# Layer 0 of a cross network on Trainium2: one tile of squares apart, and other loads for the field rows

## Chip, cores, metric

One core of one Trainium2 chip runs the kernel. The metric is the device time of one execution in microseconds (us). Engines: TensorE (PE; its weight loads are shown as PEld), VectorE (DVE), ScalarE (ACT), GpSimd (POOL) and SyncE (SP), which here only issues DMAs.

## What is computed

A recommendation model for a batch of 512. Each sample has 32 fields; a look-up in 32 tables gives 16 numbers per field. A compressed interaction network of three layers follows, then a small MLP.

```python
e = jnp.stack([tbl_f[ids[:, f]] for f in range(32)], axis=1)       # (512, 32, 16)
x0 = h = e
for i in range(3):                                                  # W0 (128, 32*32), W1 and W2 (128, 32*64)
    z = (x0[:, :, None, :] * h[:, None, :, :]).reshape(B, F * G, E)
    y = relu(einsum('oc,bce->boe', W[i], z) + b[i][None, :, None])
    x_keep, h = (y[:, :64, :], y[:, 64:, :]) if i != 2 else (y, y)
    xs.append(x_keep)
z = concatenate(xs, axis=1).sum(axis=2)                             # (512, 256)
h = maximum(concatenate([z, dense_ctx], 1) @ W_top1 + b_top1, 0)
h = maximum(h @ W_top2 + b_top2, 0)
return h @ W_top3
```

In layer 0 both factors are the fields themselves, so a pair (a, b) and a pair (b, a) have one product, and the 1024 products are 496 of different fields and 32 squares.

## The kernel before

The batch is cut into 16 chunks of 32 samples; with 16 numbers per field a chunk has 512 columns. Partitions hold pairs of fields. A chunk's looked-up rows (`emb`) are stored several times to DRAM (`scratch`, 144 rows of 512 numbers, which hold the fields in blocks of 16 in the order `BLOCKS`). From there `x_rot` is loaded: partition p of its tile t is scratch row p + t, 16 tiles of 128 x 512 (L329, two loads a chunk: tiles 0 to 5, 1536 KB, and 6 to 15, 2560 KB). `x_still` is one tile of 128 rows, four loads of 32 rows that follow each other (`load_still`, L301). A product of an x_rot tile with x_still, or with a layer's output h, gives 128 pairs.

Layer 0 has five such tiles: two groups of two (VectorE L480, TensorE L717, a fp32 matmul being two instructions in the profile) and a fifth alone: VectorE L486 multiplies x_rot's tile 4 with x_near into x_still, TensorE L721 multiplies it in fp32 with w0_sb's fifth tile. x_near is a copy of x_still in PSUM, made by ScalarE (`bring_near`, L632). Layers 1 and 2 have eight groups of two tiles each, made by VectorE (L500). Their kinds stand in `KINDS`. P goes to TensorE in fp32 (L745). S and D are split: ScalarE rounds the product to fp32r (L624, `high`), then GpSimd (S, L416) or VectorE (D, L508) subtracts it from the product (`low`), and TensorE makes three fp32r passes for each tile (L755 to L757). The weights of the split groups were split once at the start (L583, L456).

The work is software-pipelined in 17 steps. Step s does layer 1 of chunk s, layer 0 of chunk s + 1 and layer 2 of chunk s - 1, on TensorE in this order, the groups in the order of `USE`. Each engine runs its own list, and semaphores join them; the order in each list is that of the code. ScalarE in a step: roundings of layer 1, with `bring_near` for chunk s + 1 behind the third of them, then `keep` of layer 1, roundings of layer 2 with layer 0's `hand_on` (L593, relu into h) and `keep` before the fourth, `hand_on` of layer 1, three roundings of the next step's layer 1, and `keep` of layer 2, which waits for all of layer 2 on TensorE. The fifth group's rounding comes behind that, at the beginning of the next step. In step 1 `hand_on(0, 1)` and `keep(0, 1)` stand between `bring_near` and the fourth rounding. GpSimd in a step: four low_S of layer 1, the eight look-ups of chunk s + 2 (L406; steps 1 to 13 only, as chunks 0 to 2 are looked up ahead), three low_S of layer 2. SyncE in a step: it waits for the look-ups to land, issues three stores (L309), waits until these have landed, issues the four loads of x_still and the two of x_rot. In the start, stores and x_still loads of chunk 0 are shared between SyncE's and ScalarE's queue, and the rest of x_rot of chunk 0 is issued only when x_still and the first tiles have landed. PSUM: `side` holds layer 0's sum, layer 1's sum, x_near and h[0].

## Time and profile before

| what | value |
|---|---|
| median of 3 runs | 511.91 us (511.68 to 512.85) |
| profiled execution | 512.9 us |
| its span, first to last instruction | 511.1 us |
| mean granted TensorE clock | 0.994 |
| busy: TensorE | 482.7 us, 94% |
| busy: VectorE | 439.0 us, 86% |
| busy: GpSimd | 393.4 us, 77% |
| busy: ScalarE | 274.5 us, 54% |
| steady step (13 of them between 76.9 and 441 us) | 28.07 us |
| until the steady part begins | 76.9 us |

Busy time is a share over the whole span; what a stage waits for is read in the rows below. Matmuls are pipelined and overlap in the timeline, so their starts tell more than their durations. In the timeline a line with a count merges instructions that follow each other. DMA issues show the time of issue; the landing has its own row.

### The profile page before, as it was taken

The numbers are of one execution on the slowest core, as the hardware profiler recorded it, in microseconds if no ns is written. First come the engines' busy times: TensorE is split into PE (matmuls) and PEld (weight loads), VectorE is DVE, ScalarE is ACT, GpSimd is POOL, SyncE is SP. The second block draws the span as 40 slices with busy tenths as digits, with TensorE's granted clock in tenths as the row PEclk, the third lists the DMA queues.
The fourth block names the chain that finished last, engine by engine and source line by source line (L and its number), as shares of the span: only waits on it lengthen the run. The fifth ranks groups of instructions, "written<-read, shape, count | busy, mean of one in ns | idle before, by whom it ended". The sixth has DMA issues, their size and how long they took to land.

```text
span 511.1 us, 5457 instructions
## 1 busy us (share of the span) xinstructions
PE 482.7 (94%) x1632; PEld 304.8 (60%) x1632; DVE 439.0 (86%) x407; ACT 274.5 (54%) x315; POOL 393.4 (77%) x260
## 2 busy tenths in 40 slices
PE   0598899999999999999999999999999999999997
PEld 0135556666575656566665756565666657566656
DVE  0366998999999999999999999999999999996650
ACT  2043756474747566564747485665647474854431
POOL 6886688897988888888989888888889895573430
PEclk9999999999999999999999999999999999999997
DMA  6578717354271818072543618180725436110000
GB/s 225 159 276 331 306 61 269 111 187 189 67 310 29 348 28 344 10 282 94 193 183 99 276 47 329 28 341 18 279 94 198 180 122 252 62 53 0 1 1 0
DMA packets 24243, 81.56 MB, mean 160 GB/s; under 512 B 4961, under 2 KB 16865, under 8 KB 20130
## 3 DMA queue, kind: packets, MB, share of 16 engines
q1 hardware_dynamic: 19762, 80.01, 41.0%
q0 software_dynamic: 4096, 1.06, 2.1%
q10 hardware_dynamic: 368, 0.30, 0.2%
q8 instruction: 8, 0.13, 0.1%
q14 instruction: 9, 0.07, 0.0%
HBM read 76.62 MB, written 4.72 MB: 159 GB/s over the span
## 4 chain that ended last, share of the span: by engine, by line
PE 86%; POOL 4%; DVE 3%; DMA 2%; issue 2%; ACT 2%; ACTq 0%; DVEq 0%
PE y L745 16%; PE side L717 10%; PE side L745 9%; PE side L755 8%; PE side L757 8%; PE side L756 7%; PE y L755 7%; PE y L757 7%; PE y L756 7%; POOL emb L406 3%; PE side L721 3%; PE side L818 2%; POOL low_S L416 1%; DVE rough L500 1%; DMA x_still<-scratch 1%
## 5 line engine op out<-in xcount | busy, mean ns | idle before, releaser
L416 POOL TENSOR_TENSOR low_S<-rough,high_S 128x1024 fp32r<-128x1024 f32 x112 | 265.8, 2399 | 61.5 <-ACT high_S L624 61.2
L406 POOL DMA_INDIRECT emb<-in_tables,rows_sb x128 | 124.6, 973 | 36.7 <-issue 34.4
L624 ACT ACTIVATE high_S<-rough 128x1024 fp32r<-128x1024 f32 x112 | 118.4, 1058 | 53.6 <-DVE rough L500 52.7
L508 DVE TENSOR_TENSOR low_D<-rough_d,high_D 128x1024 fp32r<-128x1024 f32 x64 | 78.3, 1223 | 24.2 <-ACT high_D L624 23.7
L745 PE MATMUL y<-prod,wp_sb 128*128 128x512 f32 x200 | 94.0, 592 | 0.5 <-DVE prod L500 0.5
L500 DVE TENSOR_TENSOR rough<-x_rot,side 128x1024 f32<-128x1024 f32 x64 | 77.6, 1213 | 8.6 <-ACT side L593 8.6
L624 ACT ACTIVATE high_D<-rough_d 128x1024 fp32r<-128x1024 f32 x64 | 65.7, 1027 | 30.3 <-PE side L757 18.5
L593 ACT ACTIVATE kept<-side,cb_sb 64x512 f32<-64x512 f32 x31 | 21.2, 683 | 84.2 <-PE side L757 83.7
L755 PE MATMUL side<-high_S,w_high 128*128 128x512 f32 x120 | 58.9, 490 | 1.9 <-POOL low_S L416 1.8
L717 PE MATMUL side<-prod,w_sb 128*128 128x512 f32 x128 | 57.7, 593 | 2.9 <-DVE prod L480 2.9
L745 PEld LDWEIGHTS y<-prod,wp_sb 128*128 128x128 f32 x200 | 37.7, 189 | 35.6 <-issue 33.0
L500 DVE TENSOR_TENSOR rough<-x_rot,h 128x1024 f32<-128x1024 f32 x48 | 58.2, 1212 | 0.2
L500 DVE TENSOR_TENSOR prod<-x_rot,h 128x1024 f32<-128x1024 f32 x48 | 58.2, 1212 | 0.0
L745 PE MATMUL side<-prod,wp_sb 128*128 128x512 f32 x120 | 56.3, 591 | 0.0
L755 PE MATMUL y<-high_S,w_high 128*128 128x512 f32 x104 | 48.0, 462 | 1.5 <-POOL low_S L416 1.5
L757 PE MATMUL side<-high_S,w_low 128*128 128x512 f32 x120 | 47.1, 392 | 0.0
L756 PE MATMUL side<-low_S,w_high 128*128 128x512 f32 x120 | 46.8, 390 | 0.0
L717 PEld LDWEIGHTS side<-prod,w_sb 128*128 128x128 f32 x128 | 24.0, 189 | 28.5 <-issue 24.9
L757 PE MATMUL y<-high_S,w_low 128*128 128x512 f32 x104 | 40.9, 393 | 0.0
L756 PE MATMUL y<-low_S,w_high 128*128 128x512 f32 x104 | 40.5, 390 | 0.0
L755 PE MATMUL y<-high_D,w_high 128*128 128x512 f32 x68 | 39.7, 584 | 0.5 <-DVE low_D L508 0.5
L500 DVE TENSOR_TENSOR rough_d<-x_rot,side 128x1024 f32<-128x1024 f32 x32 | 39.1, 1223 | 0.0
(68 smaller groups left out, 651.7 us busy)
## 6 DMA issues: line engine op xcount, KB each, us to landing
x_rot<-scratch SPq DMA_DIRECT2D x15, 2560.0 KB, 12.0
x_rot<-scratch SPq DMA_DIRECT2D x15, 1536.0 KB, 6.2
x_still<-scratch SPq DMA_DIRECT2D x61, 64.0 KB, 1.8
scratch<-emb SPq DMA_DIRECT2D x16, 192.0 KB, 2.0
emb<-in_tables,rows_sb POOLq DMA_INDIRECT x128, 2.3
x_rot<-scratch SPq DMA_DIRECT2D x1, 2048.0 KB, 8.8
x_rot<-scratch SPq DMA_DIRECT2D x2, 768.0 KB, 5.4
x_rot<-in_w_split SPq DMA_DIRECT2D x1, 1408.0 KB, 8.7
```

What stands on the lines that cost most here:

```text
L406: nc.gpsimd.indirect_dma_start(out=emb[:, k, j, :], out_offset=None, in_=tables, in_offset=bass.IndirectOffsetOnAxis(ap=rows_sb[:, k, j:j ...
L416: nc.gpsimd.tensor_tensor(low["S"][:, at, :, :], rough[:, slot("rough S", k, layer, g), :, :], high["S"][:, at, :, :].bitcast(F32), ALU.su ...
L500: nc.vector.tensor_tensor(dst, x_rot[:, (k - layer) % SLOTS, GT * g:GT * g + GT, :], twice(h[layer][:, :]), ALU.mult).then_inc(s_made[laye ...
L508: nc.vector.tensor_tensor(low["D"][:, at, :, :], rough_d[:, :, :], high["D"][:, at, :, :].bitcast(F32), ALU.subtract).then_inc(s_low["D"][ ...
L593: return nc.scalar.activation(dst, bank(c, layer)[part, :], ACT.Relu, bias=cb_sb[part, layer:layer + 1])
L624: nc.scalar.activation(high[kind][:, slot(f"parts {kind}", k, layer, g), :, :], src, ACT.Copy).then_inc(s_high[layer], 1)
L717: mm = nc.tensor.matmul(y[0][:, :], w0_sb[:, GT * g + t, :], prod[:, slot("P", k - 1, -1, g), t, :], start=g == 0 and t == 0, stop=False)
L721: nc.tensor.matmul(y[0][:, :], w0_sb[:, T0, :], x_still[:, k % SLOTS, :], start=False, stop=True).then_inc(s_used[-1], 1)
L745: mm = nc.tensor.matmul(total, wp_sb[:, OF["P"].index((l, g)), t, :], prod[:, slot("P", k, l, g), t, :], start=start and t == 0, stop=stop ...
L755: nc.tensor.matmul(total, w_hi, hi, start=start and t == 0, stop=False)
L756: nc.tensor.matmul(total, w_hi, lo, start=False, stop=False)
L757: mm = nc.tensor.matmul(total, w_lo, hi, start=False, stop=stop and t == GT - 1)
```

## The change

Layer 0's pairs of different fields are laid out in four tiles, x_rot's tiles 1 to 4, and the 32 squares in a tile of their own. Tile 0 holds the fields so that all 32 stand in rows 32 to 63 and again in 96 to 127, and half of them each in the first 16 rows of the other two quarters. ScalarE squares tile 0 into x_near (when VectorE has made the four products) and rounds it into `sq_parts`; VectorE puts the rest, square minus rounded square, into rows 32 to 63 (`square_low`, behind the second group of layer 2). `w_sq` holds the rounded weights in rows 32 to 63 and 96 to 127 and the weights' rest in the other rows, so that one fp32r matmul of 128 rows stands for the three passes. It takes the place of L721; L486 is gone. For the new order of the fields the scratch has other blocks and one row more in front, the three stores are cut otherwise (the same 576 rows of 512 bytes), and each of the four x_still loads reads two runs of 16 rows that lie apart. In the start there is one load more (tile 0).

```diff
-BLOCKS = [0, 1, 1, 0, 1, 0, 0, 1, 0]
+BLOCKS = [0, 0, 0, 1, 1, 1, 1, 0, 0]
+
+ROW_0 = 1
...
-STILL = [0, 39, 0, 40]
+
+FIRST_0 = 1
+STILL = [41, 105, 53, 116, 8, 57, 53, 112]
+
+
+LOW, HIGH, SECOND = slice(F, 2 * F), slice(3 * F, 4 * F), (slice(0, F), slice(2 * F, 3 * F))
+SQUARES = FIELD[:P]
+assert sorted(SQUARES[LOW]) == sorted(SQUARES[HIGH]) == [*range(F)]
+assert sorted(SQUARES[q.start + n] for q in SECOND for n in range(HALF)) == [*range(F)]
 
 GT = 2
 NG = T // GT
-NG0 = T0 // GT + 1
+NG0 = T0 // GT
+USES0 = NG0 + 1
...
-        w0_sb = sb("w0_sb", [P, T0 + 1, O])
+        w0_sb = sb("w0_sb", [P, T0, O])
+        w_sq = sb("w_sq", [P, O], F32R)
+        sq_parts = sb("sq_parts", [P, C], F32R)
...
-        def windows(c, row, tiles):
-
-            v = scratch[c, row:row + 1, :]
+        def windows(c, tile, tiles):
+
+            v = scratch[c, ROW_0 + tile:ROW_0 + tile + 1, :]
             return bass.AP(v.tensor, v.offset, [[C, P], [1, tiles * C]])
...
-            v = scratch[c, HALF * first:HALF * first + 1, :]
+            v = scratch[c, ROW_0 + HALF * first:ROW_0 + HALF * first + 1, :]
             return bass.AP(v.tensor, v.offset, [[C // Q, parts], [HALF * apart * C, times], [1, C // Q]])
 
         def load_still(eng, c, k, quarters=range(Q)):
 
             for q in quarters:
+                a, b = STILL[2 * q:2 * q + 2]
+                v = scratch[c, ROW_0 + a:ROW_0 + a + 1, :]
                 eng.dma_start(x_still[F * q:F * q + F, k, :],
-                              scratch[c, STILL[q]:STILL[q] + F, :]).then_inc(s_still[k], 16)
+                              bass.AP(v.tensor, v.offset, [[(b - a) * C, 2], [C, HALF], [1, C]])).then_inc(s_still[k], 16)
 
         def store_piece(eng, c, k, at):
 
-            part, first, times = ((slice(0, P), 0, 3), (slice(0, G), 5, 2), (slice(G, P), 2, 1))[at]
+            part, first, times = ((slice(0, G), 0, 3), (slice(G, P), 3, 4), (slice(0, G), 7, 2))[at]
             n = part.stop - part.start
             rows = emb[:, k, :, :].rearrange("p (a j) e -> p a (j e)", a=1)
-            eng.dma_start(blocks(c, first, 3, times, n),
+            eng.dma_start(blocks(c, first, 1, times, n),
                           rows[part, :, :].to_broadcast([n, times, JC * E])).then_inc(s_store, 16)
...
-                sp.wait_ge(s_used[-1], NG0 * (c - SLOTS + 1))
+                sp.wait_ge(s_used[-1], USES0 * (c - SLOTS + 1))
                 sp.wait_ge(s_store, stored(c))
                 load_still(sp, c, k)
...
             store_piece(sp, 0, 0, 0)
 
             sp.wait_ge(s_store, stored(0))
-            load(0, 0, 0, GT, s_start[0])
+            load(0, 0, FIRST_0, FIRST_0 + GT, s_start[0])
             load_still(sp, 0, 0, [Q - 1])
-            load(0, 0, GT, T0 + 1, s_start[1])
+            load(0, 0, FIRST_0 + GT, FIRST_0 + T0, s_start[1])
+            load(0, 0, 0, FIRST_0, s_square)
 
             sp.wait_ge(s_start[0], 16)
             sp.wait_ge(s_still[0], 16 * Q)
-            load(0, 0, T0 + 1, PART_0, s_x[0][0])
+            load(0, 0, FIRST_0 + T0, PART_0, s_x[0][0])
             load(0, 0, PART_0, T, s_x[0][1])
 
             store(1, 0, 1)
...
-            nc.vector.tensor_tensor(w0_sb[:, :, :], w0_sb[:, :, :], w0t_sb[:, :, :], ALU.add).then_inc(s_w0ready, 1)
...
+            dve.wait_ge(s_wsqHigh, 1)
+            for rows in SECOND:
+                nc.vector.tensor_tensor(w_sq[rows, :], w0t_sb[rows, T0, :], w_sq[rows, :].bitcast(F32),
+                                        ALU.subtract).then_inc(s_wsq, 1)
...
+                for g in range(NG0):
...
-                    nc.vector.tensor_tensor(prod[:, slot("P", k - 1, -1, g), :, :], x_rot[:, k, GT * g:GT * g + GT, :],
+                    nc.vector.tensor_tensor(prod[:, slot("P", k - 1, -1, g), :, :], x_rot[:, k, FIRST_0 + GT * g:FIRST_0 + GT * g + GT, :],
                                             twice(near), ALU.mult).then_inc(s_made0, 1)
-                if first:
-
-                    dve.wait_ge(s_made0, NG0 - 1)
-
-                nc.vector.tensor_tensor(x_still[:, k, :], x_rot[:, k, T0, :], near, ALU.mult).then_inc(s_made0, 1)
+
+            def square_low(c):
+
+                dve.wait_ge(s_sqHigh, c + 1)
+                nc.vector.tensor_tensor(sq_parts[LOW, :], x_near[LOW, :], sq_parts[LOW, :].bitcast(F32),
+                                        ALU.subtract).then_inc(s_sqLow, 1)
...
                     dve.wait_ge(s_h[0], 2 * (s + 1))
                     if edge == 0:
 
+                        dve.wait_ge(s_square, 16)
                         dve.wait_ge(s_x[0][0], loads(0, 0))
...
                 if edge == 0:
+                    square_low(1)
                     return
...
                     make(s, k, edge, 1, g)
                     if g and kind_of(1, g - 1) == "D":
                         take_low(s - 1, k, 1, g - 1)
+                    if g == SQUARE_AFTER and (edge is None or s + 1 < CHUNKS):
+                        square_low(s + 1)
                     if g == SUM1_AFTER:
...
+            SQUARE_AFTER = 1
             layer0(0, 0, 0, -1)
+            square_low(0)
             over_steps(dve, step)
...
+            nc.scalar.activation(w_sq[:, :], w0t_sb[:, T0, :], ACT.Copy).then_inc(s_wsqHigh, 1)
...
-                act.wait_ge(s_used[-1], NG0 * (c + 1))
+                act.wait_ge(s_used[-1], USES0 * (c + 1))
                 hand_on(c, 0, first)
...
-                act.wait_ge(s_made0, NG0 * c)
+                act.wait_ge(s_sqLow, c)
                 nc.scalar.activation(x_near[:, :], x_still[:, k, :], ACT.Copy).then_inc(s_near, 1)
+
+            def square(c, i, k):
+
+                if isinstance(c, int) and c == 0:
+                    act.wait_ge(s_square, 16)
+                else:
+                    act.wait_ge(s_x[k][0], loads(i, k))
+
+                    act.wait_ge(s_made0, NG0 * (c + 1))
+                    act.wait_ge(s_used[-1], USES0 * c)
+                nc.scalar.activation(x_near[:, :], x_rot[:, k, 0, :], ACT.Square).then_inc(s_squared, 1)
+                act.wait_ge(s_squared, c + 1)
+                nc.scalar.activation(sq_parts[:, :], x_near[:, :], ACT.Copy).then_inc(s_sqHigh, 1)
...
+                if edge is None or s + 1 < CHUNKS:
+                    square(s + 1, i + (k + 1) // SLOTS, (k + 1) % SLOTS)
                 if edge == 0:
                     layer0(1, False)
                     return
...
+            square(0, 0, 0)
             layer0(0, True)
...
-                for g in range(NG0 - 1):
...
                     pe.wait_ge(s_made0, NG0 * c + g + 1)
                     for t in range(GT):
                         mm = nc.tensor.matmul(y[0][:, :], w0_sb[:, GT * g + t, :], prod[:, slot("P", k - 1, -1, g), t, :],
                                               start=g == 0 and t == 0, stop=False)
                     mm.then_inc(s_used[-1], 1)
-                pe.wait_ge(s_made0, NG0 * (c + 1))
-                nc.tensor.matmul(y[0][:, :], w0_sb[:, T0, :], x_still[:, k % SLOTS, :],
-                                 start=False, stop=True).then_inc(s_used[-1], 1)
+
+                pe.wait_ge(s_sqLow, c + 1)
+                nc.tensor.matmul(y[0][:, :], w_sq[:, :], sq_parts[:, :], start=False, stop=True).then_inc(s_used[-1], 1)
...
-                pe.wait_ge(s_made0, NG0 * CHUNKS)
...
+            pe.wait_ge(s_wsq, 2)
...
-    r0 = field[np.array(STILL)[p // F] + p % F][:, None] + 0 * f12[:, :T0 + 1]
-    f0 = f12[:, :T0 + 1]
+    f0 = f12[:, FIRST_0:FIRST_0 + T0]
+    r0 = field[np.array(STILL)[p // HALF] + p % HALF][:, None] + 0 * f0
     lower, upper = np.minimum(r0, f0), np.maximum(r0, f0)
-    pairs, first = np.unique(lower * F + upper, return_index=True)
-    assert len(pairs) == F * (F + 1) // 2
-    none = np.full(r0.size, F * F)
-    at_a, at_b = none.copy(), none.copy()
-    at_a[first] = pairs
-    at_b[first] = np.where((lower == upper).ravel()[first], F * F, (upper * F + lower).ravel()[first])
+    pairs, first = np.unique(np.where(lower < upper, lower * F + upper, F * F), return_index=True)
+    assert len(pairs) == F * (F - 1) // 2 + (pairs[-1] == F * F)
+    pairs, first = pairs[:F * (F - 1) // 2], first[:F * (F - 1) // 2]
+    at_a, at_b = np.full((P, T0), F * F), np.full((P, T0), F * F)
+    at_a.ravel()[first] = pairs
+    at_b.ravel()[first] = pairs % F * F + pairs // F
+    squares = np.array([f * F + f for f in SQUARES])
+    for rows in SECOND:
+        squares[rows.start + HALF:rows.stop] = F * F
+    at_b = np.concatenate([at_b, squares[:, None]], axis=1)
```

## Rows read from the trace of the kernel before

**Rows 1.** Windows view, one step: length, busy time (count) per engine, clock, DMA share.
```profile
266.27:294.34 28.07, 28.07 (x98) 18.00 (x97) 26.91 (x26) 16.68 (x19) 24.36 (x17) 1.00 0.45 172
```

**Rows 2.** Waits in the same step: us in total, times, longest.
```profile
ACT kept L593 <- PE side L757: 5.5, 1, 5.5
...
PEld y L755 <- POOL low_S L416: 0.2, 1, 0.2
```

**Rows 3.** Waits between 105 and 434 us, TensorE's weight loads.
```profile
PEld y L755 <- POOL low_S L416: 2.3, 12, 0.2
```

**Rows 4.** Timeline: start, duration, engine, line, tiles, count [idle before, releaser].
```profile
270.97 2.39 POOL L416 TENSOR_TENSOR low_S<-rough,high_S 128x1024 fp32r<-128x1024 f32 x1
...
273.50 0.41 PE L755 MATMUL y<-high_S,w_high 128*128 128x512 f32 x1
...
282.68 0.69 ACT L593 ACTIVATE kept<-y,cb_sb 128x512 f32<-128x512 f32 x1 [0.28 <-PE y L757]
...
284.39 4.78 POOL L416 TENSOR_TENSOR low_S<-rough,high_S 128x1024 fp32r<-128x1024 f32 x2 [1.06 <-ACT high_S L624]
...
299.03 7.10 POOL L416 TENSOR_TENSOR low_S<-rough,high_S 128x1024 fp32r<-128x1024 f32 x3
```

**Rows 5.** Chain of work, 268 to 275 us: start, us, what.
```profile
269.71 0.86 PE side L721 x2
...
272.51 0.23 PE y L756
```

**Rows 6.** Groups by line: tiles, shapes, count | busy us, mean ns | idle.
```profile
L486 DVE TENSOR_TENSOR x_still<-x_rot,side 128x512 f32<-128x512 f32 x15 | 10.2, 680 | 0.0
...
L632 ACT ACTIVATE side<-x_still 128x512 f32<-128x512 f32 x15 | 9.0, 603 | 0.4
```

**Rows 7.** The line L301, issues of x_still for chunk 1 (34.9 to 36.2).
```profile
DMA to landing us min/median/max: 1.7/1.8/1.9
```

**Rows 8.** The line L329, the two issues for chunk 1.
```profile
DMA to landing us min/median/max: 6.2/9.2/12.1
```

**Rows 9.** Timeline of SyncE's queue: start and duration of the issue, count.
```profile
34.88 1.73 SPq L301 DMA_DIRECT2D x_still<-scratch  x4
36.65 0.90 SPq L329 DMA_DIRECT2D x_rot<-scratch  x2
49.75 1.71 SPq L309 DMA_DIRECT2D scratch<-emb  x3
...
165.08 1.83 SPq L301 DMA_DIRECT2D x_still<-scratch  x4
```

**Rows 10.** Timeline of VectorE, 176 to 179 us.
```profile
177.16 2.34 DVE L480 TENSOR_TENSOR prod<-x_rot,side 128x1024 f32<-128x1024 f32 x2
```

**Rows 11.** The line L301 in the start, issues of x_still for chunk 0.
```profile
L301 ACTq DMA_DIRECT2D x_still<-scratch x3: 371/434/443, 17.3 to 18.2; - x3
...
DMA to landing us min/median/max: 2.8/3.7/5.9
```

**Rows 12.** Timeline of the start, engines as named.
```profile
17.45 6.67 PE L766 MATMUL side<-wp_sb,w_sb 128*128 128x512 f32 x8 [17.45 <-DMA scratch<-emb]
...
24.25 2.36 DVE L480 TENSOR_TENSOR prod<-x_rot,x_still 128x1024 f32<-128x1024 f32 x2 [7.25 <-DMA x_still<-scratch]
...
25.53 3.70 PE L717 MATMUL side<-prod,w_sb 128*128 128x512 f32 x8 [1.41 <-DVE prod L480]
...
43.06 2.34 DVE L480 TENSOR_TENSOR prod<-x_rot,side 128x1024 f32<-128x1024 f32 x2
...
56.11 0.60 ACT L632 ACTIVATE side<-x_still 128x512 f32<-128x512 f32 x1
...
59.83 2.37 POOL L416 TENSOR_TENSOR low_S<-rough,high_S 128x1024 fp32r<-128x1024 f32 x1 [2.37 <-ACT high_S L624]
```

**Rows 13.** The line L329, the two issues of 24.2 and 24.6.
```profile
L329 SPq DMA_DIRECT2D x_rot<-scratch x2: 327/380/433, 24.2 to 24.6; - x2
...
DMA to landing us min/median/max: 3.9/6.3/8.8
```

More of the change, by code:

```diff
@@ L138, in used @@
     if layer == -1:
-        return NG0 * c + g + 1
+        return USES0 * c + g + 1
     return NG * c + USE[layer].index(g) + 1
@@ L244, in dlrm_tower @@
         s_near = sem("s_near")
+        s_sqHigh = sem("s_sqHigh")
+        s_sqLow = sem("s_sqLow")
+        s_square = sem("s_square")
+        s_squared = sem("s_squared")
+        s_wsqHigh = sem("s_wsqHigh")
+        s_wsq = sem("s_wsq")
         s_h = [sem("s_h0"), sem("s_h1")]
@@ L452, in _ @@
             dve.wait_ge(s_w0, 32)
-            nc.vector.tensor_tensor(w0_sb[:, :, :], w0_sb[:, :, :], w0t_sb[:, :, :], ALU.add).then_inc(s_w0ready, 1)
+            nc.vector.tensor_tensor(w0_sb[:, :, :], w0_sb[:, :, :], w0t_sb[:, 0:T0, :], ALU.add).then_inc(s_w0ready, 1)
             dve.wait_ge(s_whigh, 1)
@@ L712, in layer0 @@
                     pe.wait_ge(s_kept[0], c)
-                for g in range(NG0 - 1):
+                for g in range(NG0):
                     pe.wait_ge(s_made0, NG0 * c + g + 1)
@@ L771, in mlp1_first @@
                 rows = slice(*LOTS[0])
-                pe.wait_ge(s_made0, NG0 * CHUNKS)
+                pe.wait_ge(s_sqLow, CHUNKS)
                 pe.wait_ge(s_kept[0], CHUNKS)
@@ L902 @@
         "dense": three_times(np.concatenate([a["dense_ctx"].T, np.ones((1, B), np.float32)])),
-        "w0a": w0[at_a].reshape(P, T0 + 1, O),
-        "w0b": w0[at_b].reshape(P, T0 + 1, O),
+        "w0a": w0[at_a],
+        "w0b": w0[at_b],
         "w_plain": np.stack([w12[:, layer, g] for layer, g in OF["P"]], axis=1),
@@ L919 @@
         args.append(nc.dram_tensor(f"in_{name}", v.shape, mybir.dt.from_np(v.dtype), kind="ExternalInput").ap())
-    args.append(nc.dram_tensor("scratch", (CHUNKS, ROWS, C), F32, kind="Internal").ap())
+    args.append(nc.dram_tensor("scratch", (CHUNKS, ROW_0 + ROWS, C), F32, kind="Internal").ap())
     args.append(nc.dram_tensor("out_y", (1, B), F32, kind="ExternalOutput").ap())
```

## The prediction, made before the changed kernel was run

> **What bounds the kernel now.** I read the windows view first, one step of the steady stretch from one start of L717 to the next: 28.07 us, with TensorE busy for all of it at a granted clock of 1.00, VectorE for 26.91 and GpSimd for 24.36 [rows 1]. That looks like a kernel that waits for TensorE alone. The view of waits corrects it. In this step a weight load of L755 stood 0.2 us behind GpSimd's low_S [rows 2], and it met that wait 12 times between 105 and 434 us, once in each of the 12 steps that pass it there [rows 3]. The timeline closes this into a ring [rows 4]. ScalarE starts `kept` at 282.68, as soon as TensorE has ended layer 2 of a chunk; only behind it does it round the fifth group of layer 1 (high_S), and GpSimd, idle for 1.06 us behind it, starts on that at 284.39. From there GpSimd has no idle stretch: two low_S, eight look-ups, then the low_S of layer 2 at 299.03, which is 16.35 us after 282.68. In the step before, that low_S started at 270.97 and TensorE's pass on it at 273.50, 2.53 later; from 273.50 to the next `kept`, 9.18. The ring is 16.35 + 2.53 + 9.18 = 28.06 us, the step itself. TensorE's own work between the two ends fits into it with about 0.05 us to spare. So TensorE and GpSimd bound the step together: a shorter TensorE before that low_S only waits for it.
>
> **The matmul.** The last fp32 matmul of layer 0 (L721) holds TensorE for 0.86 us, an fp32r pass 0.23 us [rows 5]. The change replaces one by the other: 0.63 us less work in each of 16 chunks, 10.1 us in all. Where the matmul lies decides. It stands between the end of layer 1 and the low_S of the ring, that is in the stretch where TensorE would only wait longer. In the 13 steps with look-ups (steps 1 to 13) I count it at nothing. Chunk 15's, in step 14, has no look-ups left to wait for and TensorE is busy from there to the end: -0.65 with the spare 0.05. Chunks 0 and 1 lie in the start, below.
>
> **VectorE and ScalarE.** L486 goes (0.68 us), a 32-row subtraction comes; no row has it on this path, its bounds are nothing and the 0.68 of L486 with four times the rows, and I take 0.68, a sum of nought [rows 6]. It comes two products later than L486 stood. ScalarE gets a Square, priced like the Copy of L632 at 0.60, and a rounding of about the same, 1.25 us with the wait on itself [rows 6]. Square waits for layer 0's two products, which end about 3.6 us after L632 has started; ScalarE then still has about 1.3 us of the 5.5 us in which it waits for TensorE [rows 2]. TensorE reaches the new pass 3.4 us (four matmuls at 0.86) after the end of that wait, the subtraction is ready about 0.3 us after it. Cover: 3 us; without it each us would be a us per step. If Square needed another table than Copy and Relu, each switch would be a load; the trace shows one load in all, so this has only an upper bound, two loads a step inside the 5.5 us. I take none.
>
> **The loads of x_still.** This is the unknown that decides. Today each of the four loads reads 32 rows that follow each other; the outermost entry of its pattern is 32. After the change it is 2 (two runs of 16 rows). Rows show what a load gets now: four loads of 64 KB, each landed 1.8 us after issue [rows 7]. The two x_rot loads of chunk 1 (4096 KB) landed 6.2 and 12.1 us after issue [rows 8]; the second was issued at 36.65 + 0.47 [rows 9] and landed at 49.25, x_still's last landing was at 36.2 + 1.8 = 38.0, so that is 4.19 MB in 11.2 us, 374 GB/s or 23.4 GB/s for each of 16 engines. The Trainium skill (DMA: Bandwidth & Descriptors, Why a DMA increments its semaphore by 16 and not by 1) says that the number of engines is the largest up to 16 that divides the outermost dimension of both sides, and that these are the lowest-numbered. By that rule the sum is this one; by the lower end it is the first rival's. No row here shows it.
>
> **What two engines do in the steady steps.** x_still, then the first x_rot load wait on the same two engines: 5.6 us + 4.2 us (96 KB each) + 1.3 for latency = 11.1 us after x_still's issue. In the tightest step I found x_still was issued at 165.08 [rows 9], so the load lands at 176.2; VectorE wants it at 177.16 [rows 10]. Covered, by 1 us in the tightest, and VectorE itself has 1.1 us to lose in a step [rows 1].
>
> **What they do in the start**, where nothing covers them. Chunk 0: the start waits for the last x_still load (issued at 18.2, landed 5.9 later [rows 11]; product at 24.25 [rows 12]). Two engines have 112 KB more each, 4.9 us, of which about 1.3 lies behind in x_rot: +3.5. With the pass 0.63 shorter, step 0 starts +2.9. The loads that wait for x_still (24.2 and 24.6, landed by 33.4 [rows 13]) end at 36.9, and the store of chunk 1 queues behind them. x_still of chunk 1, issued when that store has landed (34.88 [rows 9]), goes out +3.0 at 37.9 and is through at 44.5; its first x_rot load +4.2, landed 48.9 against 42.9; the second +7.0, 55.9 against 49.3. Layer 0 of chunk 1, at 43.06 today [rows 12], waits for 48.9: +5.9. Chunk 2: its last look-ups ride on step 0; the store (49.75 [rows 9]) goes to 52.6 but waits on two engines until 55.9, so x_still goes out at 56.2, where it was 3 us after the store's issue, and is through at 63.0. ScalarE wants it at 56.11 [rows 12]: +6.9. Behind L632 stand the hand-on, `kept` and the high_S that GpSimd starts on at 59.83 [rows 12], and GpSimd then carries the path to the ring. Start: +6.9.
>
> **Sum.** +6.9 (start) - 0.65 (chunk 15) + 13 x 0 = +6.2. The profiled execution took 512.9 (span 511.1 and 1.8 around it), 1.0 above the median of 511.91; so 519.1 for a like execution, and 518.1 for the median. The shares in chunk 0 and the rate under load are good to some 2 us together: 514.5 to 521.5.
>
> **Rivals.**
> Sixteen engines, GpSimd's ring (chance 0.14). The loads land as today. Then chunk 0 has 256 KB less ahead of x_still (tile 0 is loaded last), up to 0.8 us earlier, and 0.63 for the pass; chunk 1's first x_rot load, landed at 42.9 against a need at 43.06 [rows 8, 12], caps what is passed on at about 1.0. -1.0 - 0.65: 510.3. It decides against my forecast if x_still of chunk 2 lands less than 0.65 us after ScalarE wants it. This is the rival on the other side.
> TensorE alone sets the step (0.03). For it: TensorE 28.07 of 28.07 [rows 1]. 16 x 0.63: 501.8. Against it: rows 2 to 4. The Trainium skill (Perfetto Trace Analysis, Identifying the Most-Contended Engine) would have the most occupied engine improved first, which gives this time; rows 4 show a ring of the same length through an engine busy for 24.36 of 28.07.
> The clock falls (0.10). After 17.45 us of idleness TensorE's first eight instructions took 6.67 us, the eight of L717, after 1.4 us of it, 3.70 [rows 12]; both levels of clock stand there, 1.2 and 2.4 GHz. Late loads make the gaps ahead of L717 about 4.8 and 4.4 us. If that is enough, L717 takes 3.4 more; 1.8 to 2.8 of it reaches chunk 2: 521.
> Loads late in every step (0.06). If two engines gave 15 GB/s each instead of 23.4 on rows of 2 KB, x_still takes 8.7 us and x_rot lands 2 us late in a tight step; less VectorE's 1.1, 0.9 x 13 = +12: 530. It decides from a landing 12.1 us after issue.
> The matmul gains nothing and the loads nothing (0.03): 511.9.
>
> **Numbers.** Forecast 518.1, chance 0.64. A measurement of this kernel can tell about 0.2%, 1.0 us, from no change. Slower by more: 0.64 + 0.10 + 0.06 = 0.80; faster by more: 0.14 + 0.03 - 0.01 for a small gain = 0.16; within: 0.04. Range 510.0 to 521.5: it takes in the first rival and leaves out the far ends of the others.
>
> **What would show it.** x_still's landing: near 7 us after issue with four loads in the queue, not 1.8 (if 1.8, the first rival). Steady step: 28.07 with TensorE idle for about 0.6 us in front of L755 behind GpSimd; 27.44 would make the second rival right. Chunk 2's L632 near 63. Wrong would be a step above 28.1, a table load in the steps, or a wait of TensorE for the subtraction.

## The result and the profile after

The changed kernel takes **527.25 us** (median; 526.41 to 528.65), beside 512.38 for the kernel before, run together with it: ratio 1.0282, 95% interval 1.0250 to 1.0313. The forecast was 518.1 and its range ended at 521.5. The direction is right, the size is not: +14.9 us instead of +6.2. The profiled execution has a span of 525.5 us.

First the steady steps, since the matmul was shortened in each of them. The windows view of one step of the changed kernel, columns as in [rows 1]:

```profile
282.66:310.74 28.08, 27.70 (x97) 17.80 (x96) 27.18 (x26) 17.89 (x21) 24.34 (x16) 1.00 0.48 172
```

The step is as long as before; TensorE now has 0.38 us of it without work. Its waits between 105 and 451 us, beside [rows 3]:

```profile
PEld y L806 <- POOL low_S L439: 9.4, 12, 1.0
...
PE y L806 <- POOL low_S L439: 4.1, 11, 0.6
...
DVE prod L507 <- DMA x_rot<-scratch: 1.3, 3, 0.6
```

L806 is the old L755. It stood behind GpSimd for 2.3 us in 12 steps and now for 9.4: the time that the fp32r pass saves is spent there. VectorE waited for x_rot 3 times, 1.3 us in all. The 12 steps from 113.98 to 451.16 take 28.10 us each, where those from 97.65 to 434.53 took 28.07 before. So the steady steps neither win nor lose, and the 14.9 us must lie elsewhere.

They lie in the start. The chain of work between 26 and 80 us, and behind it SyncE's queue. Line names: L507 is the old L480, L768 the old L717, L773 the new pass, L667 the old L632, L323 and L351 the loads of x_still and x_rot, L331 the stores, L429 the look-ups:

```profile
30.75 5.62 PE side L768 x8
36.36 0.24 PE side L773
...
40.38 9.47 POOL low_S L439 x4
...
52.49 6.40 DMA emb<-in_tables,rows_sb
...
60.29 2.10 DMA scratch<-emb
...
64.51 7.95 DMA x_still<-scratch
...
72.48 0.60 ACT side L667
```

```profile
29.45 0.80 SPq L351 DMA_DIRECT2D x_rot<-scratch  x2
30.30 2.19 SPq L331 DMA_DIRECT2D scratch<-emb  x3
39.85 2.68 SPq L323 DMA_DIRECT2D x_still<-scratch  x4
42.58 0.91 SPq L351 DMA_DIRECT2D x_rot<-scratch  x2
58.91 2.00 SPq L331 DMA_DIRECT2D scratch<-emb  x3
62.41 2.71 SPq L323 DMA_DIRECT2D x_still<-scratch  x4
```

Chunk 2's near copy started at 56.11 in [rows 12]; now it starts at 72.48, **16.4 us later**. Its x_still was issued from 62.41 and the last part landed at 72.46: 10 us, where the kernel before needed 3. The two x_rot loads of chunk 1, beside [rows 8]:

```profile
DMA to landing us min/median/max: 10.2/13.1/16.0
```

TensorE's two layer-0 groups in the start, beside [rows 12]:

```profile
30.75 5.62 PE L768 MATMUL side<-prod,w_sb 128*128 128x512 f32 x8 [7.74 <-DVE prod L507]
...
54.18 5.83 PE L768 MATMUL side<-prod,w_sb 128*128 128x512 f32 x8 [4.82 <-DVE prod L507]
```

They waited 7.7 and 4.8 us for the product and then took 5.6 and 5.8 us, where it was 3.70 and 3.67 before: over the two groups the granted clock was 0.66 and 0.63, where it was 1.00. The windows view from the end of the second wait on has 0.54, a mixture of the two levels (1.2 and 2.4 GHz):

```profile
53.00:59.00 6.00, 4.82 (x7) 2.05 (x8) 2.84 (x3) 1.20 (x2) 0.65 (x2) 0.54 0.40 165
```

At the end, from the last start of layer 0 (434.53 and 451.16), the kernel before took 76.57 us and this one 74.34. Up to 0.63 of that can be the last chunk's pass. The rest goes with the clock: over the last 10 us the granted clock was 0.68 before and 0.86 here. That second part is not the change's: in the profiles below this stretch is between 74.1 and 76.4, with and without the squares. The budget: +16.4 in the start, -2.2 at the end, +0.2 in the steps, together +14.4 of span.

### The profile page after: what moved, and what is told of

It reads as the page before. It is cut to its first block, busy times and chain, and to the rows that moved or that the text cites. A ratio compares the mean times of both kernels' runs of the same rounds, so it can differ in the third digit from the quotient of the medians.

```text
span 525.5 us, 5504 instructions
## 1 busy us (share of the span) xinstructions
PE 479.1 (91%) x1616; PEld 302.2 (58%) x1616; DVE 443.9 (84%) x409; ACT 293.3 (56%) x348; POOL 391.9 (75%) x260
## 4 chain that ended last, share of the span: by engine, by line
POOL 40%; PE 24%; issue 16%; DMA 14%; ACT 2%; SPq 2%; DVE 1%; ACTq 1%; POOLq 0%; DVEq 0%
POOL low_S L439 22%; POOL emb L429 18%; DMA emb<-in_tables,rows_sb 6%; PE y L796 6%; DMA scratch<-emb 5%; DMA x_still<-scratch 3%; PE y L806 3%; PE y L808 3%; PE y L807 3%; SPq L331 2%; PE side L768 2%; PE side L869 2%; PE side L796 1%; PE side L808 1%; PE side L806 1%
## 5 line engine op out<-in xcount | busy, mean ns | idle before, releaser
L429 POOL DMA_INDIRECT emb<-in_tables,rows_sb x128 | 123.1, 962 | 36.7 <-issue 34.1
L659 ACT ACTIVATE high_D<-rough_d 128x1024 fp32r<-128x1024 f32 x64 | 65.7, 1026 | 24.0 <-PE side L808 16.9
L768 PE MATMUL side<-prod,w_sb 128*128 128x512 f32 x128 | 61.8, 628 | 12.6 <-DVE prod L507 12.6
L806 PE MATMUL side<-high_S,w_high 128*128 128x512 f32 x120 | 59.4, 495 | 6.9 <-POOL low_S L439 6.9
L806 PE MATMUL y<-high_S,w_high 128*128 128x512 f32 x104 | 49.0, 471 | 4.6 <-POOL low_S L439 4.5
L768 PEld LDWEIGHTS side<-prod,w_sb 128*128 128x128 f32 x128 | 25.6, 202 | 40.4 <-issue 30.7
L678 ACT ACTIVATE side<-x_rot 128x512 f32<-128x512 f32 x16 | 9.6, 602 | 63.6 <-DVE prod L507 33.6
L528 DVE TENSOR_TENSOR rough_d<-x_rot,h 128x1024 f32<-128x1024 f32 x32 | 39.2, 1225 | 0.4
L806 PE MATMUL y<-high_D,w_high 128*128 128x512 f32 x68 | 38.8, 570 | 0.6 <-DVE low_D L536 0.5
```

The lines of the kernel that those rows point to most:

```text
L429: nc.gpsimd.indirect_dma_start(out=emb[:, k, j, :], out_offset=None, in_=tables, in_offset=bass.IndirectOffsetOnAxis(ap=rows_sb[:, k, j:j ...
L528: nc.vector.tensor_tensor(dst, x_rot[:, (k - layer) % SLOTS, GT * g:GT * g + GT, :], twice(h[layer][:, :]), ALU.mult).then_inc(s_made[laye ...
L659: nc.scalar.activation(high[kind][:, slot(f"parts {kind}", k, layer, g), :, :], src, ACT.Copy).then_inc(s_high[layer], 1)
L768: mm = nc.tensor.matmul(y[0][:, :], w0_sb[:, GT * g + t, :], prod[:, slot("P", k - 1, -1, g), t, :], start=g == 0 and t == 0, stop=False)
L806: nc.tensor.matmul(total, w_hi, hi, start=start and t == 0, stop=False)
```

## The experiments

Each ratio is to the kernel before, run on the same chip in the same call.

**Is it the two-run loads, and does the ring hold?** Four kernels. The first takes each x_still load of the changed kernel apart into two of 16 consecutive rows:

```diff
+PIECES, LATER = [2, 2, 2], 2
...
-                a, b = STILL[2 * q:2 * q + 2]
-                v = scratch[c, ROW_0 + a:ROW_0 + a + 1, :]
-                eng.dma_start(x_still[F * q:F * q + F, k, :],
-                              bass.AP(v.tensor, v.offset, [[(b - a) * C, 2], [C, HALF], [1, C]])).then_inc(s_still[k], 16)
+                for n in range(pieces):
+                    a, rows = STILL[2 * q + n], F // pieces
+                    v = scratch[c, ROW_0 + a:ROW_0 + a + 1, :]
+                    runs = [[(STILL[2 * q + 1] - a) * C, 2]] if pieces == 1 else []
+                    eng.dma_start(x_still[F * q + rows * n:F * q + rows * n + rows, k, :],
+                                  bass.AP(v.tensor, v.offset, runs + [[C, HALF], [1, C]])).then_inc(s_still[k], 16)
```

`PIECES` is the number of loads for each quarter in chunks 0, 1 and 2, `LATER` that from chunk 3 on.

> The changed kernel, but each x_still load is issued as two loads of 16 rows that follow each other (eight a chunk). My theory (two-run loads are served by two of the sixteen DMA engines, and all of the loss comes from that, in the start): landings near 2 us after issue again, bring_near of chunk 2 back near 56 us, granted clock near 0.99, steady step 28.07, time 510 to 512 us. Rival (the loss comes from the rest of the change: 64-row stores, the Square chain, the wait for it): 525 to 528 us.

Measured: 517.89 us, ratio 1.0072 (1.0047 to 1.0097). Each load lands as before, 1.8 us after issue (median for chunk 2), and three quarters of the loss are gone (by the ratios; 9.4 us by the medians). But 0.7% stays: the time lies between the 510 to 512 of my theory and its rival. The near copy of chunk 2 starts at 62.30, 6.2 later than before (this profiled execution took 519.85 us, the longest of this kernel's seven and 2.0 above their median):

```profile
47.94 4.77 DMA emb<-in_tables,rows_sb
...
54.03 2.10 DMA scratch<-emb
...
59.29 2.98 DMA x_still<-scratch
62.30 0.60 ACT side L670
```

The second puts only the two-run form into the kernel before, with the same data:

```diff
-                              scratch[c, STILL[q]:STILL[q] + F, :]).then_inc(s_still[k], 16)
+                              bass.AP(v.tensor, v.offset, [[APART[q] * C, 2], [C, HALF], [1, C]])).then_inc(s_still[k], 16)
```

> The kernel before, with the x_still loads alone changed to two runs of 16 rows that lie apart (the same fields, the rest as it was). My theory: the loss of the change comes with this edit alone: about 527 us (+15), start of GpSimd's ring in step 1 near 91 us instead of 74.4, steady step 28.07. Rival (loss from the rest of the change): 512 us.

Measured: 528.04 us, ratio 1.0268 (1.0230 to 1.0306). This edit alone gives the loss of the whole change.

The third has 16-row loads in chunks 0 to 2 and two-run loads from chunk 3 on.

> The changed kernel with loads of 16 rows for chunks 0 to 2 only; chunks 3 to 15 keep the two-run loads. My theory (covered in the steady steps): as one_run within 1 us, though x_still and x_rot of the later chunks land 3 us later. Rival (two-run loads cost in every step): each step above 28.1, time 515 us or more.

Measured: 517.74 us, ratio 1.0085 (1.0056 to 1.0114), that of 16-row loads everywhere. In the steady steps the two-run loads cost nothing; the cost is the start's.

The fourth has 16-row loads everywhere, and GpSimd makes its eighth look-up behind the first low_S of layer 2, that is outside the ring's critical stretch:

```diff
-                    look_up(k2)
+                    look_up(k2, range(JC - LAST_LOOKS))
...
-                    for g in [g for l, g in OF["S"] if l == 1]:
+                    for n, g in enumerate([g for l, g in OF["S"] if l == 1]):
                         take_low(s - 1, k, 1, g)
-
-            FIRST_2 = 5
+                        if ahead and n == 0:
+                            look_up(k2, range(JC - LAST_LOOKS, JC))
+
+            FIRST_2, LAST_LOOKS = 5, 1
```

> one_run, and GpSimd issues the eighth look-up of each step behind the first low_S of layer 2 instead of ahead of it; nothing else. Ring theory: GpSimd's way from kept to that low_S shortens by 1.25 us, so TensorE no longer waits for it and the step falls from 28.07 to 27.44 us, its own work: 13 x 0.63 = 8.2 us less than one_run, 502 to 504 us. Rival (TensorE or VectorE bounds the step, or the gather then lands too late): no gain over one_run, 510 to 512 us.

Measured: 512.15 us, ratio 0.9984 (0.9959 to 1.0008), by the ratios 0.9% or 4.5 us less than with 16-row loads alone (5.7 us by the medians). The 8.2 us expected were not reached. The windows view shows a short step and a long one:

```profile
350.61:378.06 27.45, 27.45 (x96) 17.79 (x95) 26.18 (x25) 17.66 (x21) 24.36 (x17) 1.00 0.48 173
378.06:406.29 28.23, 27.72 (x96) 17.80 (x95) 28.08 (x26) 17.86 (x22) 24.07 (x17) 1.00 0.48 179
```

With the ring loosened a step can fall to 27.45, 0.63 under 28.08: there the shorter matmul is worth what it saves. But this holds in some steps only. The 12 from 101.50 to 434.19 take 27.72 us each, where they take 28.11 with 16-row loads alone: 0.39 of the 0.63. In the long step VectorE was busy for 28.08 of 28.23 us, and TensorE waited 0.5 us for its low_D.

**Is the gain the move's own?** The same move in the kernel before, the same edit.

> The kernel before, with only GpSimd's eighth look-up moved behind the first low_S of layer 2. Theory A (in the kernel before, TensorE's own work and the ring through GpSimd are equally long, 28.05 and 28.06 us a step): taking 1 us out of the ring alone brings nothing, 0 to -0.7 us in all, steps of 28.0. Theory B (the move is worth its own time wherever it is made, and the shorter matmul nothing): 13 steps of 27.4, -8 us, 504.

Measured: 511.87 us, ratio 0.9973 (0.9948 to 0.9999), steps of 28.03 to 28.04. Beside [rows 1] TensorE is still busy for all of the step:

```profile
265.45:293.49 28.04, 28.04 (x98) 18.08 (x97) 26.91 (x26) 16.67 (x19) 24.39 (x16) 1.00 0.47 172
```

So ring and TensorE bound the step together, as forecast. The shorter matmul alone gives nothing (28.10), the looser ring alone 0.04 us a step, both together 0.35 on average and 0.6 in the shortest steps (beside 28.07).

**Which chunk's loads cost?** Two-run loads in one chunk only, 16-row loads in the others: one entry of `PIECES` is 1 instead of 2.

> x_still as two loads of 16 consecutive rows each in all chunks but chunk 0, which has the four two-run loads of the change. The same in chunk 2 alone cost 2.5 us. Theory A (the start is one chain, each early chunk's two-run loads add their own part): chunk 0's product moves from 25.1 to 29.5, as in the changed kernel, step 0 and with it the last look-ups of chunk 2 by as much; x_still of chunk 2 then goes out and lands 4 us later, 522. Theory B (the late product of chunk 0 is hidden behind the loads of the chunks that follow, and chunks 0 and 1 cost only together or in chunk 1): under 1 us, 518.

> x_still as two loads of 16 consecutive rows each in all chunks but chunk 1, which has the four two-run loads of the change. Theory A (as for chunk 0, each adds its own part): its x_still and first x_rot load occupy two engines until some 3 to 4 us later, and chunk 2's look-ups, which also use these two, land late; what is missing of 9.4 us when chunk 0 has 4.3 and chunk 2 2.5 is 2.6: 520.5. Theory B (chunk 1 has slack, as nothing of it but its layer 0 is wanted before chunk 2's loads): 518.

> x_still as two loads of 16 consecutive rows each in all chunks but chunk 2, which has the four two-run loads of the change. Theory A (each early chunk's two-run loads add their own delay, because the start is one chain from chunk 0's loads over chunk 2's to the ring): only the last landing of chunk 2's x_still moves, from 6.2 to about 8.5 us after its issue (128 KB on each of two engines at 17 GB/s, with the queue empty ahead of it), so +2.5 to +4 on the kernel with 16-row loads everywhere: 521. Theory B (the loss is chunk 2's alone, the rest is hidden behind it): the whole 9.4 us comes back, 527.

| two-run loads in | median us | ratio (95%) | over 16-row loads |
|---|---|---|---|
| no chunk | 517.89 | 1.0072 (1.0047 to 1.0097) | |
| chunk 0 | 524.45 | 1.0214 (1.0169 to 1.0259) | 6.6 us |
| chunk 1 | 518.42 | 1.0107 (1.0056 to 1.0158) | 0.5 us |
| chunk 2 | 520.40 | 1.0130 (1.0080 to 1.0181) | 2.5 us |
| all | 527.25 | 1.0282 (1.0250 to 1.0313) | 9.4 us |

The last column is by the medians; by the ratios it is 7.3, 1.8, 3.0 and, for all, 10.8 us. Either way the parts make up the whole within the intervals, which are 2 to 3 us wide each way. Chunk 0 weighs most and more than the 4 us expected, chunk 2 as expected; chunk 1 lies between its two theories, and its near copy of chunk 2 is 0.5 us later (62.82).

**What is left with 16-row loads?** The kernel before, each load cut into two of 16 rows, nothing else:

> The kernel before, with each x_still load of 32 consecutive rows made as two of 16, so eight issues per chunk instead of four and nothing else. The new kernel with 16-row loads is 5 us slower than the kernel before. Theory A (most of that is the issues: SP takes 0.46 us for each, 1.8 us more ahead of chunk 2's x_still, which landed 0.16 us before it was wanted, and some 0.5 us in chunk 0): +2 to +3 us, ratio 1.004 to 1.006, the other 2 us are from TensorE's clock in layer 0 of chunk 0 and 1. Theory B (the issues are hidden and the 5 us come from the squares or the clock alone): ratio 1.000 to 1.002. Theory C (all of it from the issues): 1.0097.

Measured: 518.48 us, ratio 1.0084 (1.0055 to 1.0113). The squares are not in this kernel, and the loss is that of the kernel with them: theory C, all of it comes with this edit. SyncE's queue shows how: eight loads of x_still take 3.57 us to issue where four took 1.73, in chunk 1 and again in chunk 2. Chunk 1's x_rot loads go out 3.0 us later (39.70 instead of 36.65), chunk 2's stores 2.8 us (52.56 instead of 49.75), and the last x_still load of chunk 2 a further 1.8. Its near copy is at 60.81 instead of 56.11. Layer 0 of chunk 1, after a wait of 2.3 us, took 5.32 us instead of 3.67, at a granted clock of 0.69. So a share of the clock is in this kernel too; the next runs bound it:

```profile
47.47 5.32 PE side L718 x8
...
60.81 0.60 ACT side L633
```

**Does the clock count?** More warming matmuls in the changed kernel:

```diff
-            WARM_BEFORE, WARM_BETWEEN = 4, 4
+            WARM_BEFORE, WARM_BETWEEN, WARM_NEXT = 11, 4, 5
-                    layer(0, 0, 0, 0, lambda: layer0(1, 1, False), L0_WITHIN)
+                    layer(0, 0, 0, 0, lambda: (keep_warm(WARM_NEXT, y[1]), layer0(1, 1, False)), L0_WITHIN)
```

> The changed kernel with more warming matmuls of TensorE in the start: eleven instead of four ahead of chunk 0's layer 0, and five more ahead of chunk 1's. In the changed kernel TensorE stood idle for 7.7 and 4.8 us ahead of these two, and each then took 5.6 to 5.8 us where it was 3.7. Theory A (the clock gate is one of the causes of the loss, and what it cost passes on to the ring's start): both go back to about 3.7 us, 1.9 us of it reaches chunk 1 and chunk 2's look-ups, so 1.5 to 3.5 us less than the changed kernel, about 524.5. Theory B (the loads alone set the start; the slower matmuls are hidden behind them): L768 shorter again, the time that of the changed kernel within 0.5 us, 527.

Measured: 527.54 us, ratio 1.0251 (1.0202 to 1.0300). Both groups have their old duration and nothing is won:

```profile
33.98 3.70 PE L768 MATMUL side<-prod,w_sb 128*128 128x512 f32 x8 [1.16 <-DVE prod L507]
...
56.98 3.67 PE L768 MATMUL side<-prod,w_sb 128*128 128x512 f32 x8 [2.01 <-DVE prod L507]
```

Theory B on the time. (This profile's own start was late by 3 us, with chunk 0's last look-up, 5.2 us in landing; it took 531.49 us, 4 above the median.) With 16-row loads and the moved look-up it is the same, with six (and three ahead of chunk 1) and with eight warming matmuls:

> 16-row loads everywhere, the eighth look-up moved behind the first low_S of layer 2, and more warming in the start: six instead of four ahead of chunk 0's layer 0, three more ahead of chunk 1's. Theory A (in the kernel with 16-row loads the clock still falls in gaps of 2.1 and 2.6 us and costs the 1.5 to 1.7 us by which each of the two layer-0 groups is longer than in the kernel before): ratio to the kernel before 0.993 to 0.996, some 2 to 3 us less than without the warming. Theory B (the start is held by the 16-row loads' issues and look-ups, not by the clock): same as without the warming, 0.998.

> As the kernel with 16-row loads, the moved look-up and six warming matmuls ahead of chunk 0, but with eight of them. With six, TensorE had stood idle for 2.55 us ahead of layer 0 of chunk 0 and the eight instructions took 5.40 us. Theory A (the gap is what lowers the clock, and chunk 0's layer 0 lies on the way to the ring): 3.7 us instead of 5.4, 1 to 1.7 us less than with six, ratio to the kernel before 0.994. Theory B (what chunk 0 gains there is lost again at the loads of chunk 2): L773 shorter, the ratio unchanged at 0.997.

Measured: ratios 0.9968 (0.9943 to 0.9993) and 0.9971 (0.9950 to 0.9992), where it was 0.9984: at most some 0.8 us, inside the intervals. With eight, chunk 0's layer 0 takes 3.70 us, where it took 5.40 with six, and the ratio is the same. Chunk 2's stores are issued at 53.27, no earlier than with 16-row loads alone (52.73), where chunk 0's layer 0 took 5.40 us, or with the move (51.88). The chain shows why:

```profile
26.86 3.70 PE side L773 x8
...
46.69 6.57 DMA emb<-in_tables,rows_sb
```

The last look-up is issued 1.3 us earlier than with 16-row loads alone (47.94) and takes 6.57 us to land instead of 4.77. It stands behind something. In the nine profiles that have both landings, the last look-up of chunk 2 landed within 0.5 us of chunk 1's second x_rot load: 49.73 and 49.25 before, 58.89 and 59.06 after, 52.71 and 52.38 with 16-row loads. That the look-up waits for the load is read from this coincidence; the stores behind such a load are tried below, the look-up by itself isn't.

The kernel with the move and no extra warming leaves the clock unexplained. In its profile chunk 0's layer 0 took 3.70 us after a wait of 2.84, longer than waits after which it took 5.40 elsewhere, and chunk 1's was slow:

```profile
26.28 3.70 PE L773 MATMUL side<-prod,w_sb 128*128 128x512 f32 x8 [2.84 <-DVE prod L512]
...
46.96 6.42 PE L773 MATMUL side<-prod,w_sb 128*128 128x512 f32 x8 [3.98 <-DVE prod L512]
```

So what lowers the clock in the start isn't settled by these runs, only that it is worth little time.

**Is it the look-ups or the queue ahead of them?** All eight look-ups of chunk 2 at the start of GpSimd's program, where it idles for 8.8 us in the changed kernel; then, besides, chunk 2's stores issued ahead of that x_rot load:

```diff
-            FIRST_2 = 5
+            FIRST_2 = 8
```

```diff
-            load(1, 1, PART, T, s_x[1][1])
             store(2, 0, 2)
+            load(1, 1, PART, T, s_x[1][1])
```

(Both also make SyncE wait for `s_wsq` ahead of chunk 2's second x_rot load, which overwrites the weights staged there.)

> The changed kernel with all eight look-ups of chunk 2 issued at the start of GpSimd's program (FIRST_2 = 8 instead of 5), where it stands idle for 8.8 us in the changed kernel, instead of three of them behind step 0's low_S. Theory A (in the start, chunk 2's last look-ups are held up by chunk 1's second x_rot load: in nine kernels they land within 0.5 us of it, however early they are issued; the stores and x_still of chunk 2 follow from there): the look-ups are landed by 37, the stores are issued at about 43.5 and land with the x_rot load at 59, 2.5 to 3.4 us before those of the changed kernel (62.4); x_still of chunk 2 by as much earlier, 524 to 525. Theory B (the look-ups are late because they are issued late, behind step 0's low_S at 52.5, and what they then need is their own): the stores land at 46 to 50 and the time falls by up to 9 us, 518.

> As the kernel before it in this list (the changed kernel, all look-ups of chunk 2 at the start), and chunk 2's stores issued ahead of chunk 1's second x_rot load instead of behind it. Theory A (each transfer waits for what was issued ahead of it on the two engines that it shares with x_still and x_rot): the stores land with the first x_rot load, at 53 to 54; x_still of chunk 2 goes out then, but queues behind the second x_rot load and lands at about 67, where it was 72.5 in the changed kernel: 521 to 523. Theory B (order on the queue makes no difference): as the kernel before it.

Measured: 525.87 us (1.0235, 1.0195 to 1.0274) and 525.22 us (1.0216, 1.0171 to 1.0261), where the changed kernel has 527.25 (1.0282). In the first the stores were issued from 46.9 on and landed up to 14.3 us later, with the x_rot load, which landed 15.4 us after its issue at 46.44. This profile's start was late by 3.3 us for a reason of its own (chunk 0's last look-up took 5.0 us to land, 2.4 in the changed kernel's); its chunk 2 was still no later than the changed kernel's. The view of the stores' line, 46.5 to 49 us:

```profile
L331 SPq DMA_DIRECT2D scratch<-emb x3: 635/641/653, 46.9 to 48.3; - x3
...
DMA to landing us min/median/max: 12.1/12.5/14.3
```

With the order changed, the stores land with the first x_rot load and x_still of chunk 2 goes out at 54.40 instead of 62.41:

```profile
44.08 2.29 SPq L331 DMA_DIRECT2D scratch<-emb  x3
46.41 0.60 SPq L351 DMA_DIRECT2D x_rot<-scratch  x1
54.40 2.71 SPq L323 DMA_DIRECT2D x_still<-scratch  x4
```

The near copy starts at 68.32, 4.2 earlier. Theory A in both places and in direction; in the time the two steps together give 2.0 us by the medians and 3.4 by the ratios, of the 4 to 6 expected, with intervals of 2 us each way. The first step alone (1.4 and 2.4 us) can't be told from nothing with certainty.

The same two steps on the version with 16-row loads, the moved look-up and eight warming matmuls:

> 16-row loads everywhere, the moved look-up, eight warming matmuls (0.997 of the kernel before), and all eight look-ups of chunk 2 at the start. Theory A (chunk 1's second x_rot load sets when chunk 2's stores land): the stores land at 53 instead of 56.7, x_still of chunk 2 at 58.5 instead of 61.8; against it, step 0's low_S starts up to 1.8 us later, which chunk 0's and 1's work can take. 3 us less: ratio 0.991. Theory B (GpSimd's later low_S is passed on): 0.997 or more.

> As the one with 16-row loads and all look-ups of chunk 2 at the start, and chunk 2's stores issued ahead of chunk 1's second x_rot load. Theory A: the stores land at 47 to 48 behind the first x_rot load, x_still of chunk 2 is issued at once and lands behind the second x_rot load at 54 to 56, before ScalarE wants it; the second x_rot load lands 2 us later than it did, at 54.8, before VectorE wants it at 57.5. The ring starts 5 to 7 us earlier than with neither: ratio 0.985. Theory B (something else of step 0 and 1, GpSimd's low_S or TensorE, holds the ring by then): no more than the 3 us of the one without the order changed, 0.991.

Measured: 510.09 us, ratio **0.9939** (0.9917 to 0.9961), and 509.42 us, ratio **0.9927** (0.9902 to 0.9953). Both are below the kernel before, by 0.6 and 0.7%, and far below the changed one; 0.991 and 0.985 were expected. Against 0.9971 without these steps the first one's gain, 1.6 us, lies inside the intervals. In the first the near copy starts at 59.08 without a wait for x_still:

```profile
56.79 1.15 DVE rough_d L534
...
59.08 0.60 ACT side L673
```

The second brings x_still's issue forward from 53.59 to 47.76 and wins nothing that can be told apart: by then chunk 1's own products hold the start, its theory B.

These steps in the start were not tried in the kernel before. So the 0.6 to 0.7% are not shown to come from the squares. With the one pair that is matched except for the change, the moved look-up in both, the kernel before has 0.9973 and the one with the squares and 16-row loads 0.9984: no gain. By these runs the squares save 0.31 us in each of 13 steps (28.03 to 27.72), some 4 us, and the eight loads cost as much in the start (4.3 us).

## Why the prediction was wrong

**The ring** was right: TensorE waits for GpSimd's low_S, the step stays at 28.1, and taking one look-up out of the ring brings single steps to 27.45 and the mean to 27.72. The rival "TensorE alone" (501.8) is out: TensorE, whose matmuls filled 28.07 of 28.07 us, was relieved, and no steady step became shorter. The prediction put this rival beside the rule that the most occupied engine is improved first (the Trainium skill, Perfetto Trace Analysis, Identifying the Most-Contended Engine). The same section warns that for TensorE the matmuls' busy share says little about the room that is left, and looks at the weight loads instead. The trace agrees with the warning: the weight loads were busy for 18.00 of 28.07 us [rows 1].

**Chunk 15's pass**: -0.65 forecast (its own terms, 0.63 and the spare 0.05, add up to 0.68). The pass is 0.62 shorter (0.24 instead of 0.86); what of it reached the end can't be told from the clock's 1.6. **The additions of VectorE and ScalarE** are hidden, as forecast: no table load in the steps, and TensorE never waited for the subtraction there. In chunk 1 VectorE waited 1.34 us for the rounding of the squares, ahead of nothing urgent.

**The two engines** were right in kind. The two-run form alone gives the whole loss in the kernel before, and 16 consecutive rows, again an outermost entry of 16, land in 1.8 us. In the packet records of the changed kernel chunk 1's x_still moved as two unbroken streams of 64 rows, from 41.3 to 48.5 us. This is what the rule of the Trainium skill (DMA: Bandwidth & Descriptors, Why a DMA increments its semaphore by 16 and not by 1) gives, and the trace agrees. **The cover in the steady steps** held, and with less to spare than forecast: two-run loads from chunk 3 on cost no time, but VectorE waited three times for x_rot, up to 0.6 us, where 1 us was to be left. With the rate below instead of 23.4 GB/s the same sum ends 2.2 us later, 1.2 us after VectorE wants the load. That no time was lost is in part luck.

**The step that failed is the start**, where +6.9 was forecast and +16.4 measured at chunk 2's near copy. The chain was followed link by link as it ran, but its terms were too small and one wait was left out:

| | forecast | measured | miss, running |
|---|---|---|---|
| chunk 0's product | 27.75 | 29.46 | 1.7 |
| x_still of chunk 1 issued | 37.9 | 39.85 | 2.0 |
| chunk 1's second x_rot load landed | 55.9 | 59.06 | 3.2 |
| x_still of chunk 2 issued | 56.2 | 62.41 | 6.2 |
| near copy of chunk 2 | 63.0 | 72.48 | 9.5 |

Three terms were mis-sized or missing. First the rate: I took 23.4 GB/s for an engine, from x_rot loads with large packets on all 16. By the packet records the two engines moved their 128 rows of 2 KB of chunk 2 between 63.88 and 71.63, that is 131 KB each in 7.75 us or 16.9 GB/s. It isn't one fixed rate: in chunk 1 the 64 rows took 6.9 to 7.0 us, 19 GB/s. Chunk 2's is nearer to the 15 GB/s which I had put into a rival with a chance of 0.06, and there only for the steady steps. For chunk 0 it makes 6.8 us of 4.9, +1.9; for chunk 2 +2.2. Second the issue: four two-run loads take SyncE 2.7 us instead of 1.73, and I had let the issues as they were; 1 us in chunk 1 and 1 us in chunk 2. Third a wait was left out: I let chunk 2's stores land as soon as x_rot was through. They aren't even issued by then: they wait for the look-ups, which land with that x_rot load, and then take 3.5 us for issue and landing. 59.06 to 62.41 instead of 55.9 to 56.2: +3.1. Together the terms make 9.2 of the 9.5 us.

**The clock rival** (0.10, "L717 takes 3.4 more") came true in its condition, 1.9 and 2.2 us longer in the two groups, and not in its price. Both groups end ahead of look-ups which wait for the queue anyway, so it is worth nothing measurable, as the kernel with more warming shows (1.0251 beside 1.0282, with intervals of 0.5 and 0.3%). The forecast itself put chunk 2's last look-ups on TensorE's and GpSimd's path ("its last look-ups ride on step 0"), where the queue decides.

Why chunk 0 weighs 6.6 us when its product moves by 4.6 (29.68 instead of 25.12) and chunk 2's near copy by 4.5 (66.80 and 62.30) stays open. The difference of the two medians is good to some 2.6 us, which takes in 4.5; the 7.3 of the ratios just does not. The two profiles are also not alike: one took 2.0 us more than its kernel's median, the other 2.3 less, so they show the difference too small.

## What to carry to other kernels

Count a DMA's outermost entry before merging loads. Four loads with two runs were cheaper to issue than eight loads with 16 rows (2.7 and 3.57 us), and still lost 10.8 us more by the ratios, because they landed late and held up everything queued behind them. Even the eight cost 4.3 us against four plain ones, where no slack was. In a start-up chain follow each transfer to what is queued ahead of it, also on other queues, and re-derive the issue time of each link from what it waits for; a saving on an engine that only feeds such a queue is lost. Where two bounds are equally long, shorten both or neither, and look for the third: here it was VectorE, in the long step shown above.

## What was not expected of the hardware

Four two-run loads occupy the issuing queue for 2.7 us, four plain ones for 1.73. Two engines with 2 KB rows gave 17 to 19 GB/s each, under the 23.4 of an engine in x_rot loads. Chunk 2's last look-up from GpSimd's queue took 4.3 to 6.7 us to land beside x_rot loads from SyncE's, where chunk 0's, ahead of them, took 2.4 in the changed kernel (and 5.0 and 5.2 in two other profiles, for a reason not known). And the eight matmul instructions of a layer-0 group took 5.3 to 5.4 us after waits of 2.12 us (the kernel with 16-row loads), 1.91 and 2.30 us (the kernel before with 16-row loads), but 3.7 after 1.41, 1.49, 1.97 (the kernel before with the move), 2.01 with more warming ahead of it, and even 2.84 us (16-row loads and the move): the length of the wait alone doesn't tell which clock follows.
